# Low parts of the output weights on GpSimd instead of VectorE, in a kernel of four conditional residual layers

## The diff under test

In step 0 of each block the low parts of `W_O[0]` and `W_O[1]`, eight subtractions of 128x512, are made by GpSimd (`low_pieces`) and left out of VectorE's order (`low_splits`). The high parts stay on ScalarE. Of a set's four pieces, GpSimd makes two at point 0, and one each at points 1 and 2.

```diff
+        def low_splits(phase, s):
+            return splits(phase, s) if phase != 0 else ((), (), (), ())
...
+            def low_pieces(phase, s, point, blk):
+                if phase == 0:
+                    for u, c in splits(phase, s)[point]:
+                        pool.wait_ge(w_high[u], KD * blk + c + 1)
+                        pool.tensor_tensor(w_l[u][:, c], w_raw[u][:, c], w_h[u][:, c].bitcast(F32), ALU.subtract
+                                           ).then_inc(w_low[u], 1)
...
                 if k:
                     low_k(*k)
+                low_pieces(phase, 0, 0, blk)
                 if v:
                     scale_probs(j, 1, 1)
                 if k:
                     rstd_q(k[0], k[2])
+                low_pieces(phase, 0, 1, blk)
+                low_pieces(phase, 0, 2, blk)
                 if v:
                     scale_probs(j, 1, 2)
                     scale_probs(j, 1, 3)
...
                 next_weights(phase, 0, 2, blk)
+                low_pieces(phase, 1, 0, blk)
                 if v:
                     scale_probs(j, 0, 1)
                     scale_probs(j, 0, 2)
+                low_pieces(phase, 1, 1, blk)
+                low_pieces(phase, 1, 2, blk)
+                if v:
                     scale_probs(j, 0, 3)
                     low_v(*v)
...
-                for u, c in splits(phase, 0)[0]:
+                for u, c in low_splits(phase, 0)[0]:
                     split_piece(u, c, blk)
-                for u, c in splits(phase, 0)[1]:
+                for u, c in low_splits(phase, 0)[1]:
                     split_piece(u, c, blk)
```

More of the change, by code:

```diff
@@ L1820, in half_even @@
                 low_o(i)
-                for u, c in splits(phase, 0)[2]:
+                for u, c in low_splits(phase, 0)[2]:
                     split_piece(u, c, blk)
@@ L1828, in half_even @@
                     invert_sum(i + 1, 1, 2)
-                for u, c in splits(phase, 0)[3]:
+                for u, c in low_splits(phase, 0)[3]:
                     split_piece(u, c, blk)
@@ L1844, in half_odd @@
                 low_probs(i, 1, 1)
-                for u, c in splits(phase, 1)[0]:
+                for u, c in low_splits(phase, 1)[0]:
                     split_piece(u, c, blk)
@@ L1854, in half_odd @@
                     sum_q(queries[0], 1)
-                for u, c in splits(phase, 1)[1]:
+                for u, c in low_splits(phase, 1)[1]:
                     split_piece(u, c, blk)
@@ L1861, in half_odd @@
                     mask_scores(*scores, 3)
-                for u, c in splits(phase, 1)[2]:
+                for u, c in low_splits(phase, 1)[2]:
                     split_piece(u, c, blk)
@@ L1870, in half_odd @@
                     low_vn(*keys)
-                for u, c in splits(phase, 1)[3]:
+                for u, c in low_splits(phase, 1)[3]:
                     split_piece(u, c, blk)
```

## The program it belongs to

```python
x = x + _L0_cond_ref(...); x = x + _L1_cond_ref(...); x = x + _L2_cond_ref(...)
...
q = jnp.einsum('bsd,ed->bse', x, Wq).reshape(bsz, seqlen, HQ, D)     # 32 heads of 128, 8 of keys and values
k = ...; v = ...                                                     # rms norm and rotation of q and k
scores = jnp.einsum('bqhd,bkhd->bhqk', q, k_all) * SCALE             # 512 cached keys and 128 new ones
probs = jax.nn.softmax(jnp.where(valid, scores, -1e+30), axis=-1)
o = jnp.einsum('bhqk,bkhd->bqhd', probs, v_all).reshape(bsz, seqlen, HQ * D)
x = x + jnp.einsum('bse,de->bsd', o, Wo)
```

## The kernel as it stood

| engine | busy us | share of the span |
|---|---|---|
| PE (TensorE matmul) | 1399.7 | 97% |
| DVE (VectorE) | 965.4 | 67% |
| ACT (ScalarE) | 849.5 | 59% |
| POOL (GpSimd) | 617.9 | 43% |

### One profiled run, no edit

One profiled execution on the slowest core, in us unless ns is written; L12 is line 12 of the kernel. 1 busy time (PEld: TensorE's weight loads), 2 busy tenths in 40 slices (PEclk: granted clock), 3 DMA queues, 4 the chain that ended last, 5 costly groups with the idle time before them and its releaser, 6 DMA issues. The chain is left out here.

```text
span 1448.8 us, 31626 instructions
## 1 busy us (share of the span) xinstructions
PE 1399.7 (97%) x7360; PEld 1159.1 (80%) x7360; DVE 965.4 (67%) x2052; ACT 849.5 (59%) x2178; POOL 617.9 (43%) x782
## 2 busy tenths in 40 slices
PE   7999999986899999999999999999999999999997
PEld 4488889974688888888888888788888888888885
DVE  5254455663766777877667678776776877766674
ACT  1123234344666666777666667766666777666664
POOL 2000000003455555665555555555555665555552
PEclk9999999997999999999999999999999999999999
DMA  7532214442122222331222233222212432222210
GB/s 210 165 109 75 76 51 167 161 165 83 43 53 59 53 52 82 112 113 52 54 66 58 53 111 115 83 54 54 59 51 72 124 112 54 55 54 68 53 55 15
DMA packets 133641, 119.62 MB, mean 83 GB/s; under 512 B 87225, under 2 KB 112954, under 8 KB 130826
## 3 DMA queue, kind: packets, MB, share of 16 engines
q1 hardware_dynamic: 120794, 80.24, 20.0%
q0 software_dynamic: 7408, 31.63, 7.0%
q10 hardware_dynamic: 5312, 6.29, 1.2%
HBM read 109.70 MB, written 12.71 MB: 84 GB/s over the span
## 5 line engine op out<-in xcount | busy, mean ns | idle before, releaser
L584 POOL TENSOR_SCALAR prob<-prob,rden 128x640 f32<-128x640 f32 x256 | 212.2, 834 | 244.2 <-DVE rden L1749 243.9
L1295 ACT CAST pt_h<-ps 128x512 fp32r<-128x512 f32 x320 | 184.3, 587 | 222.8 <-PE ps L953 222.1
L1755 DVE TENSOR_TENSOR pt_l<-ps,pt_h 128x512 fp32r<-128x512 f32 x320 | 217.0, 688 | 129.8 <-ACT pt_h L1295 129.3
L1289 ACT ACTIVATE prob<-ps,negmax 128x640 f32<-128x640 f32 x256 | 205.6, 804 | 59.8 <-DVE negmax L1744 57.8
L1744 DVE CUSTOM_DVE_ANT_0 ps<-ps,mask,rs_q 128x640 f32<-128x640 f32 x256 | 226.6, 886 | 20.5 <-PE ps L939 17.8
L591 POOL TENSOR_TENSOR k_l<-kc,k_h 128x512 fp32r<-128x512 f32 x64 | 83.1, 1300 | 358.0 <-ACT k_h L1301 357.9
L953 PE MATMUL ps<-ident,prob 128*128 128x128 f32 x1280 | 182.0, 272 | 0.0
L953 PEld LDWEIGHTS ps<-ident,prob 128*128 128x128 f32 x1280 | 153.7, 140 | 25.5 <-POOL prob L584 0.6
L743 PE MATMUL ps<-w_h,x_hl 128*128 128x512 f32 x384 | 161.4, 420 | 6.3 <-DVE w_l L1642 3.5
L745 PE MATMUL ps<-w_h,x_hl 128*128 128x512 f32 x384 | 152.8, 398 | 0.0
L744 PE MATMUL ps<-w_l,x_hl 128*128 128x512 f32 x384 | 152.3, 397 | 0.0
(11 more groups left out here) (224 smaller groups left out, 3196.7 us busy)
## 6 DMA issues: line engine op xcount, KB each, us to landing
kc<-in_k_cache SPq DMA_DIRECT2D x512, 32.0 KB, 1.8
vc<-in_v_cache SPq DMA_DIRECT2D x512, 32.0 KB, 1.7
x_hl<-x_scratch POOLq DMA_DIRECT2D x30, 512.0 KB, 3.8
w_raw<-in_w SPq DMA_DIRECT2D x8, 1024.0 KB, 5.0
turn<-turn_scratch SPq DMA_DIRECT2D x32, 256.0 KB, 2.6
w_raw<-in_wq POOLq DMA_DIRECT2D x6, 1024.0 KB, 6.0
w_raw<-in_wo POOLq DMA_DIRECT2D x6, 1024.0 KB, 5.5
w_gu<-in_w_gu SPq DMA_DIRECT2D x11, 512.0 KB, 3.6
```

Source lines behind the costliest of these rows:

```text
L584: pool.tensor_scalar(prob[s][:, h], prob[s][:, h], rden[:, s, h:h + 1], 1.0, ALU.mult, ALU.mult).then_inc(prob_ready, 1)
L1289: act_e.activation(prob[s][:, h], s_ps[:, h % 2, 0:KEYS], ACT.Exp, bias=negmax[:, s, h:h + 1], scale=-1.0, accum_out=den[:, s, h:h + 1]).t ...
L1295: act_e.copy(pt_h[(s + t) % 2][:], ps[:, PT[t % 2]]).then_inc(pt_high, 1)
L1755: dve.tensor_tensor(pt_l[x][:], ps[:, PT[t % 2]], pt_h[x][:].bitcast(F32), ALU.subtract).then_inc(pt_low, 1)
```

## Expected

TensorE was taken as the bound in the attention stage; 3 x 5.1 + 3.3 us for the first set and 4 x 0.4 us for the second gave 20 us, less a few tenths: 1472 us, range 1464 to 1479 us.

## On the chip

The edit cost 1.6% of the run time.

The changed kernel took 1474.24 us as the median of four runs (1472.41 to 1479.18), the kernel before 1452.89 us (four runs, 1451.08 to 1455.38): 1.016 times as long, 95% interval 1.014 to 1.018. The change makes it slower by about 21 us.

A forecast was written before the change was run, and what follows sets the result against it.

The forecast's parts named there:

- the gain to be had small: Attention stage, TensorE's waits for VectorE: gain of some 0.9 us in each later block, up to 2.6 us in the first.
- the 0.5 and 0.2 us that the prediction names: TensorE's waits for VectorE, once a block: 0.5 us for low probabilities, 0.2 us for the last low part of output weights.
- the fourth piece of the first set would come late: GpSimd's order: last two pieces end near 658.1 us, while TensorE began the projection needing all four at 653.10 us.
- 5.1 was said: Start of the projection in each of three blocks: TensorE stands still about 5.1 us for the fourth piece.
- the forecast's own times, 658.1 and 653.10 us: Later block: 658.1 us is the forecast end of GpSimd's last two pieces, 653.10 us when TensorE began the projection before.
- 3.3 was said: First block: pieces end near 385.0 us, the projection began at 381.69 us, so TensorE stands still 3.3 us.
- The term of 0.3 to 0.5 us a block for the second set: Two second-set pieces ahead of a half's last scaling on GpSimd use up its slack: 0.3 to 0.5 us each block.
- about 20 us of delay: Sum over four blocks: 3 x 5.1 + 3.3 + 4 x 0.4 = 20 us, less a few tenths of relief.

## Afterwards

### Why the prediction was right, and where it was not

The main cause of the outcome: TensorE, busy 97% of the span, stood still once in each of four blocks for GpSimd's fourth low piece of the first output weights, 23.0 us in all (6.05 us in a later block, 4.80 us in the first), and then ran the projection at half clock. With only that first set put back on VectorE the kernel took 1450.3 us (ratio to before 0.9987, interval 0.9967 to 1.0008). With all eight pieces kept on GpSimd, the first set's made earlier, and a VectorE instruction moved out of their way, it took 1454.1 us (0.9996, 0.9975 to 1.0017).

The prediction was 1472 us, range 1464 to 1479; measured 1474.24 us. Point by point:

- That TensorE is the bound and the gain to be had small (0.9 us a block, 2.6 us in the first) was right. Its waits for low probabilities and turned queries fell from 4.4 to 0.7 us in sum. The 0.9 us hold a third wait, of 0.2 us for turned queries, beside the 0.5 and 0.2 us that the prediction names.
- That the fourth piece of the first set would come late because it stands behind the sine product, the low keys, a scaling and a reciprocal root was right, and shown by making the pieces sooner: with all four directly behind the low keys the waits fell from 23.0 to 12.7 us.
- The size was a little too large: the start of the projection was put off by 4.69 us in a later block where 5.1 was said (the forecast's own times, 658.1 and 653.10 us, give 5.0), and by 2.69 us in the first (10.01 less 7.32 us after the start of the sine product) where 3.3 was said. The pieces took 1.25 us each instead of 1.3, and the last step of the root 0.20 us instead of 0.45.
- The term of 0.3 to 0.5 us a block for the second set was wrong: TensorE had no such wait, and with that set alone on GpSimd the time was that of before.
- A term was missing: the clock. The prediction let TensorE go on after the wait as if nothing had happened. In fact the granted clock fell to 0.50 (1.2 GHz) during the wait and the next matmuls stood 0.43 us apart instead of 0.23, which cost 1.9, 2.4, 1.5 and 2.2 us in the four blocks of the profiled execution. Filling the wait with 20 useless matmuls brought the pace back to 0.23 us and the time from 21.4 to 13.7 us over the kernel before, though the pieces came no sooner.
- So the total was met in part by two errors that offset each other: about 20 us of delay were forecast, 18.6 us for the first set and 1.6 us for the second, where the trace shows 16.8 us (3 x 4.69 + 2.69) and none, and nothing was forecast for the clock where it shows 7.9. Their sum, 24.7 us, lies near the 25.6 us by which the profiled execution, the longest of four, grew behind the first sine product; 1.6 of these are the program's last projection, where the clock fell as well. The medians differ by 21.4 us. That the forecast of 1472 us came so close is in part luck.

The Trainium skill, "TensorE: Matmul & The Clock Gate", Part 1, says that TensorE's clock gate knows two states, half rate and full, and that busy work lifts it. The trace agrees: 0.50 in the stretch of the projection, with starts 0.43 us apart, and 1.00 where the filler ran.

### What to carry to other kernels

Before moving work to an idle engine, ask not how busy that engine is (43% here) but what stands ahead of the piece that the bound engine needs first: the same 32 subtractions cost 21 us in one order and, in another, nothing that the times could tell from the kernel before, and at most a few us. When the bound engine is TensorE, price a wait of several us as more than its length, for the matmuls behind it run at the lower clock; here about 8 us on top of 17 in the profiled execution. Shortening such a wait need not spare that part: with waits of 2.35 and 3.5 us instead of 4.8 and 6.05 us it was still 7.6 us. And moving work off VectorE, which was not the bound, bought nothing that could be measured.

### What the runs showed of the hardware

A small VectorE instruction can be held up by GpSimd for far longer than one GpSimd instruction. The mask (tensor_scalar, 128x512, fp16 in, bf16 out, both in SBUF) takes 0.345 us. Where it met GpSimd's sine product in the kernel before it took 1.24 us, ending 0.15 us after that product. With the first set's pieces put around the sine product and the low keys, GpSimd ran six instructions without a gap, and in three of four blocks the mask took 7.13 to 7.15 us, ending 0.15 us after the last. With the mask moved to where GpSimd idles it took 0.35 us, and the kernel got 8.4 us faster (1462.54 to 1454.1 us). The VectorE instructions that read PSUM beside GpSimd showed no such stretch (0.69 us against 0.68). One that reads two operands from SBUF did: a low piece of weights, 0.68 us alone, took 1.79 us where it met the sine product in the first block of the kernel before.

The Trainium skill, "SBUF — State Buffer", "Who interferes with whom", says that VectorE and GpSimd share one pair of ports, that `tensor_scalar` can enter the modes that use it, and that whoever issues first holds it "for the whole instruction". For the kernel before the trace agrees: one GpSimd instruction long. For the masks of 7.1 us the measurement goes further, and decides: they began 0.45 us after the first of six GpSimd instructions, and five of these ended before VectorE got its turn behind the sixth. Back-to-back work alone does not explain it: in the first block of the same kernel the mask took 0.78 us and ended between two GpSimd instructions that stood without a gap. Why it got in after one instruction there and in the kernel before, and after six in the other three blocks, stays open; no run was made for it.

The clock did not fall at the same moment each time. After waits of 6.05 us it was at 0.50 when work came back. With the four pieces directly behind the low keys it was at 0.50 from the first matmul after waits of 2.35, 3.47 and 3.46 us, and fell about 1.5 us into the work after another of 3.47 us. The time at the lower clock differed among equal waits: the projection took 5.28, 4.32 and 5.04 us behind waits of 6.05 to 6.06 us, and 4.09, 5.29 and 5.29 us behind waits of 3.46 to 3.47 us. So in these traces the length of the wait did not set what the clock cost.
